# First four tiles' value products started in step 4 in column halves, with image 0's values made earlier on GpSimd

## The edit

Group 0's y products are moved from steps 6 to 9 to steps 4 to 7. Steps 4 and 5 do columns 0 to 255 (tiles 0 and 1), steps 6 and 7 columns 256 to 511, each step four of the eight key tiles. The step at which ScalarE and VectorE take group 0 out of `y` stays 10. GpSimd makes both halves of image 0's values right behind its row products, ahead of the constants; the operations are the same.

```diff
+    EARLY = 2 + LAG
...
         for i in range(len(cuts) - 1):
-            pv_at[start + i] = (g, range(cuts[i], cuts[i + 1]))
+            if g:
+                pv_at[start + i] = (g, range(cuts[i], cuts[i + 1]), 0, tiles)
+            else:
+                half, keys = i // 2, i % 2
+                pv_at[EARLY + i] = (g, range(PER * keys, PER * (keys + 1)), 2 * half, 2)
         finish_at.append(start + len(cuts) - 1)
...
         if s < B:
-            values_at[at + 3 * first], values_at[at + 3 + first] = (s, 0), (s, 1)
+            if s:
+                values_at[at], values_at[at + 3] = (s, 0), (s, 1)
...
                 row_products(0, c)
+
+            def split_values(s, c):
+
+                rows = slice(PER * c, PER * (c + 1))
+                if s >= 2:
+                    pool.wait_ge(y_ready, CHUNKS * (s - 1))
+                pool.wait_ge(x_ready[s][c], 16)
+                nc.gpsimd.tensor_copy(v_hi[s % 2][:, rows, :], x_in[s % 2][:, rows, :]).then_inc(v_hi_ready, 1)
+                pool.wait_ge(v_hi_ready, s * CHUNKS + c + 1)
+                nc.gpsimd.tensor_tensor(v_lo[s % 2][:, rows, :], x_in[s % 2][:, rows, :],
+                                        v_hi[s % 2][:, rows, :].bitcast(F32), ALU.subtract).then_inc(v_lo_ready, 1)
+
+            for c in range(CHUNKS):
+                split_values(0, c)
             nc.gpsimd.memset(ones[:], 1.0).then_inc(ones_ready, 1)
...
                 if n in values_at:
-                    s, c = values_at[n]
-                    rows = slice(PER * c, PER * (c + 1))
...
+                    split_values(*values_at[n])
...
                 if n in pv_at:
-                    g, key_tiles = pv_at[n]
-                    first, tiles = groups[g]
+                    g, key_tiles, offset, tiles = pv_at[n]
+                    first = groups[g][0] + offset
                     s = first // TILES
                     cols = slice(first % PER * P, (first % PER + tiles) * P)
-                    if key_tiles[0] == 0:
+                    to = sums(g)[:, offset * P:(offset + tiles) * P]
+                    if key_tiles[0] == 0 and offset == 0:
...
-                            last = nc.tensor.matmul(sums(g), vv[s % 2][:, i, :], pp[first // PER % 2][:, i, cols],
+                            last = nc.tensor.matmul(to, vv[s % 2][:, i, :], pp[first // PER % 2][:, i, cols],
...
-                    if key_tiles[-1] == TILES - 1:
+                    if key_tiles[-1] == TILES - 1 and offset + tiles == groups[g][1]:
                         last.then_inc(y_ready, 1)
```

## The computation

```python
# layer 0
q, k, v = x @ wq + bq, x @ wk + bk, x @ wv + bv
attn = softmax(q @ k.T * c ** -0.5)          # 1024 x 1024 for each image
x = (attn @ v) @ wp + bp + x
# layer 1
h = group_norm(x) * gamma + beta             # 32 groups
q, v, k = split(h @ w_qkv + b_qkv)
x = softmax(scale * q @ k.T) @ v @ w_out + b_out + x
```

## The kernel as it stood

| what | value |
|---|---|
| time, median of 3 runs (lowest to highest) | 282.75 us (282.43 to 283.01) |
| the profiled execution: its time, its span | 283.09 us, 281.3 us |
| busy: PE, DVE, ACT, POOL | 277.0, 228.8, 178.2, 83.3 us |
| granted TensorE clock | 1.0 throughout |
| chain that ended last: PE; of it scores L982, y L1025, pT L1000 | 98%; 32%, 31%, 20% |
| DVE maxima L806, mean of one | 1281 ns |
| DVE low part of a transpose half L820, mean of one | 682 ns |
| ACT exponentials L640, mean of one | 1156 ns |
| ACT high part of a transpose half L634, mean of one | 595 ns |

### One profiled run, no edit

One profiled execution on the slowest core, in us unless ns is written; L12 is line 12 of the kernel. 1 busy time (PEld: TensorE's weight loads), 2 busy tenths in 40 slices (PEclk: granted clock), 3 DMA queues, 4 the chain that ended last, 5 costly groups with the idle time before them and its releaser, 6 DMA issues.

```text
span 281.3 us, 4513 instructions
## 1 busy us (share of the span) xinstructions
PE 277.0 (98%) x1575; PEld 236.0 (84%) x1575; DVE 228.8 (81%) x422; ACT 178.2 (63%) x331; POOL 83.3 (30%) x131
## 2 busy tenths in 40 slices
PE   8999999999999999999999999999999999999995
PEld 8788888888888888887888888888888888888894
DVE  1899978798887998988887998869688687869962
ACT  3698666756856765675656847467566657566641
POOL 1878406705265055801102015410100101010000
PEclk9999999999999999999999999999999999999999
DMA  6211221110010100102010010111202121011212
GB/s 177 47 40 26 51 36 41 38 35 5 0 41 0 37 4 0 39 2 37 0 40 0 4 34 3 36 41 24 52 0 40 38 40 39 10 27 40 57 31 64
DMA packets 12613, 8.97 MB, mean 32 GB/s; under 512 B 2672, under 2 KB 11632, under 8 KB 12592
## 3 DMA queue, kind: packets, MB, share of 16 engines
q0 software_dynamic: 1680, 3.96, 6.7%
q1 hardware_dynamic: 10480, 4.66, 6.1%
q10 hardware_dynamic: 432, 0.07, 0.1%
HBM read 6.56 MB, written 2.13 MB: 31 GB/s over the span
## 4 chain that ended last, share of the span: by engine, by line
PE 98%; ACT 0%; issue 0%; DVE 0%
PE scores L982 32%; PE y L1025 31%; PE pT L1000 20%; PE aux L945 4%; PE aux L929 3%; PE aux L924 2%; PE aux L860 1%; PE scores L950 1%; PE scores L1025 1%; PE aux L854 1%; PE pT L854 0%; PE aux L917 0%; PE aux L889 0%; ACT o_tok L579 0%; PE pT L945 0%; PE y L945 0%
## 5 line engine op out<-in xcount | busy, mean ns | idle before, releaser
L806 DVE TENSOR_SCALAR_CACHE_REDUCE nscores<-scores,c_all 128x1024 f32<-128x1024 f32 x64 | 82.0, 1281 | 23.3 <-PE scores L982 22.9
L634 ACT ACTIVATE pT_hi<-pT 128x512 fp32r<-128x512 f32 x128 | 69.3, 595 | 25.3 <-PE pT L1000 24.4
L820 DVE TENSOR_TENSOR pT_lo<-pT,pT_hi 128x512 fp32r<-128x512 f32 x128 | 81.9, 682 | 2.8 <-ACT pT_hi L634 2.6
L640 ACT ACTIVATE probs<-nscores,neg_max 128x1024 f32<-128x1024 f32 x64 | 74.0, 1156 | 1.6 <-DVE nscores L806 1.4
L1000 PE MATMUL pT<-ident,probs 128*128 128x128 f32 x512 | 66.7, 273 | 0.0
L1000 PEld LDWEIGHTS pT<-ident,probs 128*128 128x128 f32 x512 | 59.0, 142 | 5.6 <-issue 0.6
L1025 PE MATMUL y<-pT_hi,v_hi 128*128 128x512 f32 (+1 forms) x128 | 54.5, 426 | 0.0
L982 PE MATMUL scores<-r_hi,q_hi 128*128 128x512 f32 x128 | 51.7, 404 | 0.0
L982 PE MATMUL scores<-r_lo,q_hi 128*128 128x512 f32 x128 | 50.7, 396 | 0.0
L982 PE MATMUL scores<-r_hi,q_lo 128*128 128x512 f32 x128 | 50.2, 394 | 0.0
L1025 PE MATMUL y<-pT_lo,v_hi 128*128 128x512 f32 (+1 forms) x128 | 49.5, 386 | 0.0
(11 more groups left out here) (161 smaller groups left out, 290.5 us busy)
## 6 DMA issues: line engine op xcount, KB each, us to landing
inv_all<-inv_rows POOLq DMA_DIRECT2D x15, 256.0 KB, 4.2
x_in<-in_x_dram SPq DMA_DIRECT2D x8, 256.0 KB, 3.2
out_dram<-o_tok SPq DMA_DIRECT2D x7, 256.0 KB, 2.4
out_dram<-o_tok SPq DMA_DIRECT2D x2, 128.0 KB, 1.8
inv_rows<-inv_sum POOLq DMA_DIRECT2D x15, 2.0 KB, 8.3
w_in<-in_L_conv_w_qkv_dram SPq DMA_DIRECT2D x1, 192.0 KB, 3.1
w_in<-in_L_conv_wq_dram ACTq DMA_DIRECT2D x1, 64.0 KB, 2.8
w_in<-in_L_conv_wk_dram SPq DMA_DIRECT2D x1, 64.0 KB, 3.0
```

Of the source, the lines that this page charges most:

```text
L634: nc.scalar.activation(pT_hi[g % 2][:, PER * half:PER * (half + 1), P * q:P * (q + 1)], pT[half][:], ACT.Copy).then_inc(pT_hi_ready[half], 1)
L640: nc.scalar.activation(probs[n % PBUFS][:], nscores[n % 2][:], ACT.Exp, scale=-1.0, bias=neg_max[:, n:n + 1], accum_out=row_sum[:, n:n + 1 ...
L806: nc.vector.tensor_scalar(nscores[n % 2][:], scores[n % 2][:], c_all[:, n:n + 1], None, ALU.subtract, ALU.min, accum_out=neg_max[:, n:n + ...
L820: nc.vector.tensor_tensor(pT_lo[g % 2][:, rows, cols], pT[half][:], pT_hi[g % 2][:, rows, cols].bitcast(F32), ALU.subtract).then_inc(pT_lo ...
```

## Timing with the edit

The kernel needs nearly the same time, 0.37% more.

| | before | changed |
|---|---|---|
| median of 5 runs (lowest to highest) | 282.71 us (282.41 to 283.01) | 283.62 us (283.56 to 283.91) |
| ratio, 95% interval | | 1.0037, 1.0023 to 1.005 |
| the profiled execution: time, span | 283.09 us, 281.3 us | 283.56 us, 281.8 us |
| PE, steps 4 to 9 (start of the scores of tile 4 to that of tile 10) | 21.71 us | 21.49 us |
| PE, step 10 | 4.79 us | 5.51 us |

The account below looks back on a forecast made before the run. The prediction took PE to bound the kernel, carrying 98% of the chain. From 282.75 us it subtracted 0.25 us gained in step 5 and added a 0.5 us wait in step 10, giving 283.0 us, range 282.3 to 283.7 us.

Parts of the forecast that it names:

- A gain of about 0.25 us from the idle time in step 5: Step 5: with y products ahead in step 4, PE finds everything ready for the transposes, about 0.25 us gained.
- The values no hindrance: GpSimd, free of row products at 10.4 us, has the values near 14.3 us; step 4's products start near 19.9 us.
- The hole moves to steps 8 and 9: PE, with only about 2.9 and 2.5 us of work there, reaches step 10 with VectorE and ScalarE behind it.
- the stronger form of the loss: Steps 8 to 10: VectorE and ScalarE fall further behind, transposes and y products both wait, 1.3 us in all, giving 283.8 us.
- A new wait of about 0.5 us: Step 10: y products wait for the split, done near 41.8 us, with PE ready near 41.3 us; about 0.5 us lost.
- the end of the split before the change: Step 10 of the kernel before: split of y ended at 40.6 us, 0.9 us ahead of the products at 41.49 us.
- 48 products of 256 columns cost what 24 of 512 cost: Group 0's y products on PE: halving them into twice as many leaves their total near 5.6 us.
- The forecast's own paces: y products on PE follow each other 0.12 us apart at 256 columns, 0.23 us apart at 512.
- no difference: Whole kernel: 283.0 us, no difference that matters; chance 0.75 of ending within 0.2% of the time before.

## Review

### Why the prediction was wrong

The main cause of the slower kernel is a new wait of PE in step 10: the y products of group 1 stood 0.61 us until VectorE had split group 0's sums out of the `y` bank. With ScalarE's copy and VectorE's split of group 0 moved from step 10 to step 8, and nothing else altered, the kernel took 282.78 us, against 283.52 us for the changed kernel and 282.83 us for the kernel before on the same chip, and step 10 took 4.89 us for 5.52 us.

How the wait comes about is told by the chain that ended last in the changed kernel (start us, duration us, what), which leaves PE here:

```profile
37.93 0.51 PE pT L1012 x4
38.44 0.02 issue
38.46 0.81 ACT pT_hi L646 x2
39.26 0.10 issue
39.36 0.02 ACTq L630
39.38 0.05 issue
39.43 1.24 ACT probs L652 x2
40.67 0.50 ACT r_hi L631
41.17 0.02 issue
41.19 0.70 DVE r_lo L760
41.89 0.04 issue
41.94 1.66 PE y L1038 x6
```

Group 0's sums were complete soon after 33 us, but the copy stood behind the exponentials of step 9 in ScalarE's program. As long as PE had y products in steps 8 and 9 it reached step 10's own at 41.49 us, when the split (start 39.98 us, 0.69 us long) had ended 0.8 us earlier. With steps 8 and 9 empty of them (2.90 and 2.68 us for 4.34 and 4.04 us), PE's lead over ScalarE and VectorE grew, and it was ready at 41.33 us while the split ended near 41.9 us. The Trainium skill, in "Perfetto Trace Analysis", section "Tensor Engine Instruction (MATMUL, LD_WEIGHTS)", calls ScalarE's and VectorE's queues strict first-in first-out; the trace agrees, since the copy starts at 40.56 us, 0.09 us after the start of the instruction ahead of it in the program and 7.35 us after the last product of its data ended (32.93 + 0.28 us).

Point by point:

- A gain of about 0.25 us from the idle time in step 5: right. The transposes of step 5 start without delay and take 1.04 us for 1.16 us. From the last scores product ahead of them to the first product behind them it is 1.02 us for 1.27 us.
- The values no hindrance: right. GpSimd had them at 14.5 us, the first products started at 19.84 us, and with GpSimd's part of the change alone the kernel took 282.69 us for 282.83 us, ratio 0.9995 (0.9986 to 1.0004).
- The hole moves to steps 8 and 9, the y products of step 10 wait for the split, and nothing of that is given back later: right in mechanism and place. Steps after 10 took the same times, and the transposes in step 10 (1.04 us) did not wait, so the stronger form of the loss, 1.3 us, did not occur.
- A new wait of about 0.5 us: this term was mis-sized, by 0.1 us. PE was ready at 41.33 us as forecast, but the products began at 41.94 us and not at 41.8 us: the split started at 41.19 us, took 0.7 us, and PE began 0.04 us after it. The wait was 0.61 us. The forecast had already put the end of the split before the change at 40.6 us, 0.9 us ahead of the products; the trace of the kernel before has it at 40.67 us (39.98 + 0.69), 0.82 us ahead.
- 48 products of 256 columns cost what 24 of 512 cost, about 5.6 us: this step failed too, by about 0.15 us. With the halves alone, in their old steps, steps 6 to 9 took 0.15 us more and the kernel 283.15 us, ratio 1.001 (1.0001 to 1.0019). The forecast's own paces, 0.12 and 0.23 us, give 5.76 us for 5.52 us, and it called both 5.6 us; paces rounded to 0.01 us leave such a difference open by over 0.2 us. The Trainium skill's "Perfetto Trace Analysis", section "Matmuls", says that larger products are more efficient than smaller ones; the trace agrees, weakly: 1.50 us for twelve halves, 1.47 us for six whole ones of step 8.

With both terms as measured the sum is -0.25 + 0.15 + 0.61 = +0.51 us. From the scores of tile 0 to those of tile 63 the traces show 254.82 us before and 255.33 us after, 0.51 us more. That they meet to 0.01 us is luck: with GpSimd's part of the change alone, which leaves PE's order as it was, the same way took 254.75 us, so two traces can differ by 0.07 us without a cause that matters here. Against that trace the changed kernel's two traces (255.33 and 255.38 us) are 0.58 and 0.63 us longer. With the exit of group 0 in step 8, so with the gain and the halves but without the wait, it was 254.75 us too: what is gained in step 5 and what the halves cost cancel within what the traces and the times can tell (ratio 1.0001, 0.9992 to 1.001).

The forecast had +0.25 us and called that no difference. The two errors of 0.1 and 0.15 us, both on the same side, double it. The times on one chip say +0.65 us (0.40 to 0.91 us; ratio 1.0023, 1.0014 to 1.0032), which excludes +0.25 us and holds the traces' 0.5 to 0.6 us. Its lower end still lies within the 0.2% that the forecast called no difference, as does 0.51 us (0.18%); the first comparison (ratio 1.0037, 1.0023 to 1.005) lies beyond it. What that comparison shows above 0.6 us is explained by nothing in the stretch from tile 0 to tile 63 and was not there again in the later runs. The stretch ahead of the scores of tile 0 varies from trace to trace, from 8.03 us to 8.33 us; whether it has a part in that is not shown.

### What to carry to other kernels

When work is moved out of some steps of a saturated engine, look at the first wait behind the hole: the engine arrives there early, and what releases it must have been moved forward too. A one-bank accumulator has such a wait at each change of group, and the copy that frees it should stand in the program close behind the last product, not at the step where it used to be due; here that gave back 0.63 us of step 10. In this kernel the idle time to be won was 0.25 us, so a forecast of "no difference" needed every cost known to 0.1 us, and that holds for the end of the split that releases PE and for the price of halving the products too.

### What the runs showed of the hardware

- A product of 512 columns behind transposes of 128 columns lets the next one start 0.32 us later, where the pace is 0.23 us (38.62 and 38.94 us, then 39.17 us). By that each change from transposes to products of 512 columns costs PE 0.09 us here; for products of 256 columns the first step is 0.20 us against 0.12 us (27.86 and 28.06 us, then 28.18 us). The change neither adds nor removes such places; it moves one from steps 4 to 9 into step 10, which is why step 10 is 0.72 us longer and not 0.61 us (the last 0.02 us are spread over its products), and why steps 4 to 9 are 0.22 us shorter although the halves cost something in them.
- A wait of PE can be longer than the idle time that the profile puts down for it. It gave PE 0.36 us of idle time in step 10, the wait by the differences of starts was 0.61 us, and with the wait gone the step was 0.63 us shorter.
